# A graph layer: source numbers of picked tiles read from PSUM, loaded once per iteration, and a table subtraction cut into portions

## The edit

The source numbers of both picked tiles of an iteration come in one DMA. ScalarE copies them, two 16-bit numbers in each 32-bit word, into 128 words at the end of the bank `pna`, and VectorE compares from there. 4096 is added to source and node numbers, so that a pair of them reads as an ordinary float32. As TensorE writes `pna` too (`node_agg`), it waits for both comparisons of an iteration before it does. The fold of the weights moves to the bank `pnx`. The two subtractions that split the table into bf16 parts are issued as 13 portions of at most 2 blocks in place of one instruction over 25.

```diff
-        srcb = [sb(f"srcb{q}", [P, P], U16) for q in range(NQ)]
+        srcb = sb("srcb", [P, NQ * P], U16)
...
-        pfold = pna
+        pfold = pnx
+        psrcb = pna[:, KEPT:KEPT + NQ * P // 2]
...
+            def load_sources(i):
+
                 if not (isinstance(i, int) and i == OPENING):
                     take_waits(sp)
-                    sp.wait_ge(pick_ready[q], i - OPENING)
-                sp.dma_start(srcb[q][:, :],
-                             src16_d[bass.ds(i, 1), q * P:(q + 1) * P].to_broadcast([P, P])).then_inc(srcb_in[q], 16)
+                    sp.wait_ge(srcb_kept, i - OPENING)
+                sp.dma_start(srcb[:, :], src16_d[bass.ds(i, 1), :].to_broadcast([P, NQ * P])).then_inc(srcb_in, 16)
...
-                    if is_picked(i, j + 1):
-                        load_sources(i, j + 1)
+                    if j == 0 and is_picked(i, PICKED[0]):
+                        load_sources(i)
...
+            def keep_sources(i):
+
+
+                act.wait_ge(srcb_in, i * 16 - 16 * (OPENING - 1))
+                if isinstance(i, int) and i == OPENING:
+                    act.wait_ge(rowsT_ready, NG)
+                else:
+                    take_waits(act)
+                    for q in range(NQ):
+                        act.wait_ge(pick_ready[q], i - OPENING)
+                nc.scalar.activation(psrcb, srcb[:, :].bitcast(F32), ACT.Copy).then_inc(srcb_kept, 1)
...
                         stage_tanh(*in_turn(closed(i, 1)))
+                    if j == 0 and near(i, 1, NG) and is_picked(*near(i, 1, NG)):
+                        keep_sources(near(i, 1, NG)[0])
...
                     if j == 0 and closed(i, 1) is not None:
+                        if is_picked(i, PICKED[-1]):
+                            for q in range(NQ):
+                                pe.wait_ge(pick_ready[q], i - (OPENING - 1))
                         node_agg(*in_turn(closed(i, 1)))
...
-                dve.wait_ge(srcb_in[q], i * 16 - 16 * (OPENING - 1))
+                dve.wait_ge(srcb_kept, i - (OPENING - 1))
+                row = psrcb[:, q * P // 2:(q + 1) * P // 2].bitcast(U16)
                 for b0 in range(0, NB, SPAN):
                     pk = nc.vector.tensor_tensor(pick[q][:, b0:b0 + SPAN, :],
-                                                 srcb[q][:, :].rearrange("p (a e) -> p a e", a=1)
+                                                 row.rearrange("p (a e) -> p a e", a=1)
                                                  .to_broadcast([P, SPAN, P]), node_ids[:, b0:b0 + SPAN, :],
                                                  ALU.is_equal)
...
-                        nc.vector.tensor_tensor(parts[:, 2, :, :], rest, parts[:, 1, :, :],
-                                                ALU.subtract).then_inc(part_ready[2], 1)
+                        for b0 in range(0, NB, FEW):
+                            few = slice(b0, min(b0 + FEW, NB))
+                            last = nc.vector.tensor_tensor(parts[:, 2, few, :], rest[:, few, :], parts[:, 1, few, :],
+                                                           ALU.subtract)
+                        last.then_inc(part_ready[2], 1)
...
-                        nc.vector.tensor_tensor(rest, pst[:, 0, :, :], parts[:, 0, :, :],
-                                                ALU.subtract).then_inc(rest_ready, 1)
+                        for b0 in range(0, NB, FEW):
+                            few = slice(b0, min(b0 + FEW, NB))
+                            last = nc.vector.tensor_tensor(rest[:, few, :], pst[:, 0, few, :], parts[:, 0, few, :],
+                                                           ALU.subtract)
+                        last.then_inc(rest_ready, 1)
```

More of the change, by code:

```diff
@@ L34 @@
 OPENING = 2
+AWAY = 4096
+KEPT = 384
+FEW = 2
 PIECES = 3
@@ L244, in gnn_kernel @@
         src16_out = sem("src16_out")
-        srcb_in = [sem(f"srcb_in{q}") for q in range(NQ)]
+        srcb_in = sem("srcb_in")
+        srcb_kept = sem("srcb_kept")
         part_ready = [sem(f"part_ready{k}") for k in range(PIECES)]
@@ L414, in _ @@
             sp.dma_start(src16_d, src16[:, :]).then_inc(src16_out, 16)
-            def load_sources(i, j):
-                q = PICKED.index(j)
+            def load_sources(i):
                 if not (isinstance(i, int) and i == OPENING):
                     take_waits(sp)
-                    sp.wait_ge(pick_ready[q], i - OPENING)
-                sp.dma_start(srcb[q][:, :],
-                             src16_d[bass.ds(i, 1), q * P:(q + 1) * P].to_broadcast([P, P])).then_inc(srcb_in[q], 16)
+                    sp.wait_ge(srcb_kept, i - OPENING)
+                sp.dma_start(srcb[:, :], src16_d[bass.ds(i, 1), :].to_broadcast([P, NQ * P])).then_inc(srcb_in, 16)
             def block_load(b, s=0):
@@ L753, in node_x @@
             def node_x(b, s, m):
+                if first(m):
+                    pe.wait_ge(fold_ready, 2)
                 pe.wait_ge(blk_in[s], m * 32 + 32)
@@ L930, in _ @@
             done(3)
-            nc.vector.tensor_scalar(node_p[:, :], node_f[:, :], -1.0, float(WIN), ALU.mult, ALU.add).then_inc(prep, 1)
+            nc.vector.tensor_scalar(node_p[:, :], node_f[:, :], -1.0, float(WIN + AWAY), ALU.mult, ALU.add).then_inc(prep, 1)
             nc.vector.tensor_scalar(ident[:, :], iota_f[:, :], node_f[:, 0:1], float(WIN), ALU.add,
@@ L978, in _ @@
                     nc.vector.tensor_copy(flag[:, :], pflag[0:1, 0:1]).then_inc(flag_ready, 1)
-                    nc.vector.tensor_copy(src16[:, :], pflag[0:ITERS, P:(1 + NQ) * P]).then_inc(src16_ready, 1)
+                    nc.vector.tensor_scalar(src16[:, :], pflag[0:ITERS, P:(1 + NQ) * P], float(AWAY), None,
+                                            ALU.add).then_inc(src16_ready, 1)
                     dve.wait_ge(b1_in, 16)
```

## The program it belongs to

```python
h_src = node_features[src]; h_dst = node_features[dst]
msg_in = jnp.concatenate([h_src, h_dst, edge_features], axis=-1)
messages = jax.nn.silu(msg_in @ W1 + b1) @ W2 + b2
aggregated = jax.ops.segment_sum(messages, dst, num_segments=num_nodes)
count = jax.ops.segment_sum(jnp.ones((dst.shape[0],)), dst, num_segments=num_nodes)
aggregated = aggregated / jnp.clip(count, 1.0)[:, None]
gate_in = jnp.concatenate([node_features, aggregated], axis=-1)
gate = jax.nn.sigmoid(gate_in @ Wg + bg)
transform = jnp.tanh(gate_in @ Wt + bt)
updated = gate * node_features + (1.0 - gate) * transform
x = layernorm(x + layernorm(updated) * gamma + beta)
```

## Baseline

| what | before |
|---|---|
| time, median of 3 | 504.68 us |
| profiled execution, its own time | 507.31 us |
| span in its profile | 505.2 us |
| TensorE busy (PE) | 473.2 us, 94% |
| TensorE weight load busy (PEld) | 444.5 us, 88% |
| VectorE busy (DVE) | 396.2 us, 78% |
| ScalarE busy (ACT) | 277.7 us, 55% |
| GpSimd busy (POOL) | 370.5 us, 73% |
| comparison `pick<-srcb,node_ids`, 230 of 128x640 | 96.8 us, mean 488 ns |
| gathers `gath<-psrc_d,idx`, 354 | 351.3 us, mean 992 ns |
| mean granted TensorE clock | 0.975 |

### One profiled run, no edit

One profiled execution on the slowest core, in us unless ns is written; L12 is line 12 of the kernel. 1 busy time (PEld: TensorE's weight loads), 2 busy tenths in 40 slices (PEclk: granted clock), 3 DMA queues, 4 the chain that ended last, 5 costly groups with the idle time before them and its releaser, 6 DMA issues.

```text
span 505.2 us, 18228 instructions
## 1 busy us (share of the span) xinstructions
PE 473.2 (94%) x5554; PEld 444.5 (88%) x5554; DVE 396.2 (78%) x1242; ACT 277.7 (55%) x702; POOL 370.5 (73%) x381
## 2 busy tenths in 40 slices
PE   5778999999999999999999999999999999999870
PEld 5768899999999999999999999999999999999740
DVE  8773757788888888878888888887888888887655
ACT  2647675655645655565564565556556456556520
POOL 5787777777777777777777777777777777777731
PEclk9999999999999999999999999999999999999955
DMA  7965545455444445545545444544554545454310
GB/s 221 309 176 154 166 133 125 118 139 141 127 141 122 133 127 140 126 117 143 135 124 142 126 129 126 141 129 117 143 132 126 141 123 132 125 143 134 103 32 13
DMA packets 64150, 67.91 MB, mean 134 GB/s; under 512 B 19590, under 2 KB 44125, under 8 KB 64125
## 3 DMA queue, kind: packets, MB, share of 16 engines
q1 hardware_dynamic: 46877, 39.91, 27.5%
q0 software_dynamic: 11840, 24.27, 19.7%
q10 hardware_dynamic: 5408, 3.42, 2.4%
HBM read 62.66 MB, written 4.89 MB: 134 GB/s over the span
## 4 chain that ended last, share of the span: by engine, by line
PE 81%; DMA 6%; DVE 5%; issue 3%; POOL 2%; SPq 2%; DVEq 1%; ACT 0%; POOLq 0%
PE pre L801 36%; PE pre L786 18%; PE pagg L840 17%; PE pna L776 3%; PE pagg L843 2%; DMA w1d<-in_W 2%; PE pnx L758 2%; POOL gath L507 2%; DMA gath<-psrc_d,idx 2%; DMA win<-pdst_d 1%; DMA src_d<-src 1%; PE pre L829 1%; PE pre L728 1%; SPq L401 1%; DVE pick L1160 1%
## 5 line engine op out<-in xcount | busy, mean ns | idle before, releaser
L507 POOL DMA_INDIRECT gath<-psrc_d,idx x354 | 351.3, 992 | 108.9 <-issue 95.7
L801 PE MATMUL pre<-parts,pick 128*128 128x128 bf16 x3450 | 207.9, 219 | 0.0
L801 PEld LDWEIGHTS pre<-parts,pick 128*128 128x128 bf16 x3450 | 198.5, 98 | 4.6
L641 ACT ACTIVATE h<-pre 128x512 f32<-128x512 f32 x104 | 61.6, 592 | 166.7 <-DVE pre L1152 163.6
L786 PE MATMUL pre<-win,lhs 128*128 128x128 f32 x800 | 113.4, 285 | 2.6 <-issue 1.6
L840 PE MATMUL pagg<-onehot,h 128*128 128x64 f32 x832 | 109.1, 275 | 4.6 <-DVE onehot L1145 3.9
L840 PEld LDWEIGHTS pagg<-onehot,h 128*128 128x128 f32 x832 | 102.0, 193 | 9.4 <-DVE onehot L1145 5.1
L786 PEld LDWEIGHTS pre<-win,lhs 128*128 128x128 f32 x800 | 97.1, 192 | 5.0 <-issue 1.9
L1160 DVE TENSOR_TENSOR pick<-srcb,node_ids 128x640 bf16<-128x640 uint16 x230 | 96.8, 488 | 0.8
L1152 DVE TENSOR_TENSOR pre<-pre,gath 128x512 f32<-128x512 f32 x100 | 63.2, 632 | 20.0 <-issue 7.6
L623 ACT ACTIVATE lhs<-dstb,base_col 64x512 f32<-64x512 int32 x104 | 73.4, 706 | 5.1 <-DMA lhs<-in_efT 4.5
(11 more groups left out here) (145 smaller groups left out, 335.1 us busy)
## 6 DMA issues: line engine op xcount, KB each, us to landing
dstb<-in_dst_flat SPq DMA_DIRECT2D x100, 128.0 KB
lhs<-in_efT SPq DMA_DIRECT2D x100, 128.0 KB
gath<-psrc_d,idx POOLq DMA_INDIRECT x354
win<-pdst_d SPq DMA_DIRECT2D x104, 32.0 KB
xT_blk<-in_xT SPq DMA_DIRECT2D x25, 64.0 KB, 2.4
x_all<-in_x SPq DMA_DIRECT2D x25, 64.0 KB, 3.4
xT_all<-in_xT SPq DMA_DIRECT2D x6, 256.0 KB, 4.4
srcb<-src_d SPq DMA_DIRECT2D x46, 32.0 KB
```

What stands on the lines that cost most here:

```text
L507: nc.gpsimd.indirect_dma_start(out=gath[:, j, c, :], out_offset=None, in_=psrc_d, in_offset=bass.IndirectOffsetOnAxis(ap=idx[:, j, c:c + 1 ...
L641: nc.scalar.activation(h[:, j, :, :], pre[j][:, :].rearrange("p (c f) -> p c f", f=D), ACT.Silu).then_inc(h_ready, 1)
L801: mm = nc.tensor.matmul(pre[j][:, PC * D:(PC + 1) * D], lhsT=pick[PICKED.index(j)][:, b, :], rhs=parts[:, k, b, :], start=False, stop=(b = ...
```

## Measured

Run time went up by 1.7%.

The changed kernel takes 515.0 us (median of four runs, 511.59 to 518.14) against 504.69 of the kernel before, run beside it: 1.0166 times as long, with a 95% interval of 1.0116 to 1.0217. The profiled execution took 518.14 us, its span is 516.2 against 505.2.

The account below looks back on a forecast made before the run. TensorE was taken to bound the loop at 18.01 us a turn; a ring of 18.39 us in some 21 turns adds about 8 us, shorter comparisons leave about 6, the opening counts nothing: 511 us, range 505 to 519.

Parts of the forecast that it names:

- That TensorE bounds the loop: In the loop: TensorE busy 99.84 of 100 us, a turn 18.01 us; freeing GpSimd or saving a DMA cannot shorten it.
- the wait closes a ring: In the loop: TensorE's product must wait for VectorE's second comparison, which ended 0.24 us after the product started; about 8 us lost.
- The size of the ring: Per loop turn: 4.79, 0.14 and 13.32 us plus a hand-over of 0.14, 18.39 us against 18.01, in some 21 turns.
- That comparisons free of GpSimd would give back 0.1 us a turn: In the loop: VectorE's comparisons that no longer meet GpSimd become about 0.1 us a turn shorter, leaving about 6 us of loss.
- That GpSimd's gain in the opening is worth nothing: In the opening: GpSimd gains, a gather having taken 3.09 us, but TensorE waits for window loads there; counted as nothing.
- The rival on the fast side: Opening and loop: released gathers reach TensorE through the opening and the ring is slack; 502 us; chance of a faster kernel 0.12.
- The rival on the slow side: VectorE's comparisons lose their double rate with a PSUM operand: over 4 us a turn, ending near 590 us; chance 0.15.

## Afterwards

### Why the prediction was right, and where a size was off

The main cause of the loss is one new wait: TensorE's product of `w2a` with `ablk`, once in a turn of the loop, writes the PSUM bank in which the source numbers now lie, and so waits until VectorE's second comparison of the iteration has ended. With that wait alone added to the kernel before, 22 of these products took 387.68 us, against 377.62 before and 387.66 in the whole change. With the second tile's numbers put back in SBUF, so that the wait was for the first comparison only, they took 375.54, and the kernel 0.99 times the time before.

- That TensorE bounds the loop, and that nothing which only frees GpSimd or spares a load can shorten it: right for the loop, with TensorE's own turn at 17.89 us where it waited for nothing (second tile's numbers back in SBUF, TensorE busy 100.00 of 100 us), against 18.01 before. But GpSimd was just as full in the kernel before, and freeing it shortened the part behind the loop.
- That the wait closes a ring (a turn in which TensorE waits for VectorE and VectorE for TensorE) that is longer than TensorE's own turn: right. The chain that ended last went from 81% TensorE to 42%, with 33% VectorE, and TensorE fell from 99.84 to 97.44 us busy in 100.
- The size of the ring, 18.39 us: too small, the mis-sized term of the loop. 4.79, 0.14 and 13.32 us were measured as 4.79, 0.13 and 13.30. The hand-over from the comparison to the product, put at 0.14 like the one from TensorE to VectorE, was 0.34. So a turn grew by 0.55 us and not by 0.38. Two other waits of the same product stand behind the new ones: with the new waits put last, the gap fell to 0.14 and the 22 products to 381.71 us. So TensorE's sequencer gets to them only once the new ones are met.
- That comparisons free of GpSimd would give back 0.1 us a turn: not so. Five took 2.08 us from PSUM and 2.10 from SBUF; it was the gathers that gained, from 992 to 956 ns in the mean. The Trainium skill's SBUF — State Buffer, "Who interferes with whom", says that a VectorE instruction with two SBUF inputs contends with a GpSimd instruction that reads SBUF, and that the order of issue decides which of them waits. The trace agrees that the one which comes second waits: before, five comparisons from SBUF started at 245.47 us and took 2.09, and a gather that started at 245.94 took 1.23 us; near 250 us of the changed kernel, gathers beside the comparisons that read PSUM took 0.94 to 0.99.
- That GpSimd's gain in the opening is worth nothing: right for the first product, wrong for the end. The gathers of 3.09 us behind the whole subtraction became 1.03 to 1.17 us beside the portions. The first product came at 78.69 us before, at 78.45 with the wait added, and at 78.04 in the changed kernel with its waits last, each with a clock of 0.91 to 1.00 up to there: at most 0.7 us. But the gathers were further ahead, in that kernel 41 of them started at the first product against 38 before, and 337 against 332 at the 22nd, and so TensorE did not wait for them at the end: from the 22nd product on it took 42.95 us and the changed kernel 42.96, the kernel before 48.89. The prediction put that at nothing.
- The rival on the fast side, that the freed gathers reach TensorE and the ring is slack (502 us): half of it came. The gathers reached TensorE, at the end; the ring was not slack.
- The rival on the slow side, that a comparison with a PSUM operand loses its double rate (590 us, chance 0.15): it didn't come. 640 16-bit elements come every 0.42 us from either memory, where 512 float32 elements take 0.70. The Trainium skill's VectorE: DVE Perf Modes has both readings: "The perf-mode tier table" lists `tensor_tensor` with any PSUM operand at 1×, and "Why PSUM operands drop a tier" caps any PSUM operand at 2×, and at 1× for fp32. For 16-bit operands, one of them in PSUM, the measurement bears out the second.

In sum, 8 us of loss in the turns less 2 of gain, 511 us, were forecast, and a median of 515.0 was measured. In the profiles the turns cost 10.04 us, the closing part gave back 5.93, and the opening of the profiled execution, at a lower clock, took 6.89 more. The direction and the ring were foreseen; that the sum came so near is in part luck, as a ring taken too short, a gain in the comparisons that did not come and a gain at the end that was not foreseen partly cancel.

### What to carry to other kernels

This kernel guards data that an engine keeps in a PSUM bank by the whole bank, so every other writer of the bank waits, even for other columns (the product writes 0 to 255, the numbers lie from 384 on; whether other columns need the guard was not tested). Before moving something there, look in the timeline at what ends how long before that writer starts. Here the second reader ended 0.24 us too late and the first some 11 us early, and keeping only the first in PSUM turned a loss of 1.7% into a gain of 1.0% (0.5 to 1.5%). Where a wait is known to be met last, put it behind the other waits of the same instruction; and where two engines have nearly the same work in a turn, compare the ring through both, hand-overs included, with the busier one's own time. An engine whose busy share is 76% can still be full; count the gaps ahead of its instructions too, and look at what the kernel waits for behind the loop.

### What the runs showed of the hardware

- A 16-bit `tensor_tensor` keeps its rate with an operand in PSUM: five of 128x640 in 2.08 us, against 2.10 from SBUF.
- The order of the waits ahead of one instruction of TensorE cost 0.18 us in the turns read: 0.32 us against 0.14 from the comparison's end to the product.
- Ahead of each indirect gather GpSimd had 0.30 us in which it waited for nothing: 79 gathers, 76.23 us busy, filled 100 us.
- TensorE's granted clock is not the same in every execution of one kernel: its mean was 0.964 to 0.986 over four of the changed kernel, which took 518.14 to 511.59 us. In the profile of the first it was 0.57 between 40 and 60 us, after TensorE had stood idle for 2.79 us up to 43.99 us; eight matmul instructions then took 2.08 us, where the same eight took 1.16 at full clock in the kernel before, after an idle time of 1.00 us. The first product came at 85.58 us; with the same opening and the clock at 1.00 in that stretch it came at 78.04. In the kernel before the clock was 0.50 from 480 to 490 us, after TensorE had stood idle for 1.80 us up to 478.00; its share in the longer end is not parted from that of the waits for gathers.
